# Attention's 32x32 products in six runs per token group instead of eight, with tiles in pairs and two PSUM banks each for scores and outputs

## The chip, the cores and the metric

One Trainium2 chip, and the kernel runs on one of its cores. The metric is the device time of one execution in microseconds (us), lower is better. The median of several executions is the number that counts. In the profile, PE is TensorE's matrix products, PEld its weight loads, DVE is VectorE, ACT ScalarE, POOL GpSimd and SP the engine that issues transfers.

## The reference

The input is x of 8 x 1024 tokens with 512 channels. Two branches read a layer norm of x, and their sum with x is the output:

```
xn  = layernorm(x)
qkv = xn @ W_qkv + b_qkv                   # 16 heads of 32 channels
q, k, v = heads of qkv;  q *= 32**-0.5;  k = softmax(k over its 32 channels)
attn = q @ k.T    for each token: 16 heads x 16 heads
out  = attn @ v   for each token: 16 heads x 32 channels
ffn  = ternary(w_down) applied to rms_norm(gelu(ternary(w_up) applied to rms_norm(xn)))
x + out + ffn
```

The attention mixes the heads of one token, not tokens. `ternary(w)` is sign(w) where |w| is over half of its mean magnitude, else 0.

## The kernel before

The 8192 tokens go through in 16 groups of 512 (`GT`), four tiles of 128 tokens (`TILES`) to a group. Group 0 and the last group are written out, and groups 1 to 14 are one hardware loop (`Fori`) on every engine. Each engine has its own program, and the order of work is the order in the code. Engines meet at semaphores: `wait_ge(sem, value)`.

TensorE's program of one group is `group` in the listing. For each tile n it makes K, Q and V (`project`, 12 products of 512 columns each, into the two banks `proj`) and four chunks of the up projection (`up`, 8 products of 512 columns each, for the whole group). Then come four tiles of the down projection (`down`, 32 products each, in eight pieces g). Between these stand the attention's small products:

- `scores(s, i)`: 64 calls, 16 "octets" of 8 tokens by 4 quadrants of the array. Each multiplies a 32x32 float32 block of `KT` with one of `QT` into the bank `sc`.
- `weigh(s, i)`: 64 calls that multiply the masked scores `af` with `VT` into the bank `ov`.

For tiles 0 to 2 both stand among the work of the next tile, and for tile 3 in the first tile of `down`. A stretch of small calls with no 512-column product inside is called a run here, so a group has eight runs of 64 calls. The profile shows each float32 32x32 call as two MATMUL records and two LDWEIGHTS records, so a run is 128 records of each kind.

VectorE turns the projections into the small layout (`k_turn`, `q_turn`, `v_turn`), masks the scores (`mask`), turns the outputs back (`out_turn`, two transposes), adds them to the residual (`add_x`), and closes each tile (`final`). It also does the low halves of the hidden activations (`h_parts`) and the partial sums of their squares (`h_squares`), which GpSimd adds up into `hacc` (`h_add`, L898). `turn_sums` (L357) reads `hacc` on TensorE in the first tile of `down`.

A wait whose value depends on the loop counter costs TensorE's issuing part instructions of its own (ALU_OP, EVENT_SEMAPHORE, FUSED_REGOPS). The profile lists them as PEldq, and does not count them as busy time.

Of the kernel before, what the change touches and what calls it, by code (L numbers as in the profile page):

```python
# [26 lines left out]
F32 = mybir.dt.float32  # L27
# [3 lines left out]
P = 128  # L31
# [27 lines left out]
def layer_kernel(nc, x, w_qkv, b_qkv, w_up, w_down, out):  # L59
# [17 lines left out]
    with ExitStack() as ctx:  # L77
# [6 lines left out]
        def sem(name):  # L84
# [46 lines left out]
            "KT": ((2, OCT, D), F32), "QT": ((2, OCT, D), F32), "VT": ((2, OCT, D), F32), "af": ((2, OCT, D), F32),  # L131
# [9 lines left out]
        sc = psum("sc", [P, OCT, D], F32)  # L141
        ov = psum("ov", [P, OCT, D], F32)


        w_banks = [tp[0][:].bitcast(F32), tp[1][:].bitcast(F32), sc[:].rearrange("p a b -> p (a b)"),
                   ov[:].rearrange("p n d -> p (n d)")]
# [102 lines left out]
        def _(pe):  # L249
# [62 lines left out]
            def scores(s, i):  # L312
                pe.wait_ge(consts_made, 4)
                pe.wait_ge(kT_ready, 4 * s + i + 1)
                pe.wait_ge(qT_ready, 4 * s + i + 1)
                wait_if_any(pe, af_ready, 4 * s + i)
                for n in range(OCT):
                    for q in range(4):
                        own = slice(D * q, D * (q + 1))
                        last = pe.matmul(sc[own, n], KT[own, i % 2, n], QT[own, i % 2, n], start=True, stop=True)  # L320
                last.then_inc(sc_done, 1)

            def weigh(s, i):
                pe.wait_ge(consts_made, 4)
                pe.wait_ge(af_ready, 4 * s + i + 1)
                pe.wait_ge(vT_ready, 4 * s + i + 1)
                wait_if_any(pe, o1_ready, 4 * s + i)
                for n in range(OCT):
                    for q in range(4):
                        own = slice(D * q, D * (q + 1))  # L330
                        last = pe.matmul(ov[own, n], af[own, i % 2, n], VT[own, i % 2, n], start=True, stop=True)  # L331
                last.then_inc(av_done, 1)
# [27 lines left out]
            def group(s, more, begun=False):  # L360

                for n in range(4):
# [4 lines left out]
                    if n >= 1:  # L367
                        scores(s, n - 1)
# [4 lines left out]
                    if n >= 1:  # L373
                        weigh(s, n - 1)
# [34 lines left out]
        def _(dve):  # L409
# [141 lines left out]
            def k_turn(s, i):  # L551
                dve.wait_ge(kn_ready, 4 * s + i + 1)
                wait_if_any(dve, sc_done, 4 * s + max(i - 1, 0))
                dve.transpose(KT[:, i % 2].rearrange("p n (g u) -> p g n u", u=2),
# [399 lines left out]
```

## Time and profile before

| | |
|---|---|
| median of 3 executions | 1629.63 us (1628.27 to 1630.41) |
| the profiled execution, its own time | 1628.89 us |
| its span, first to last instruction | 1627.2 us |
| PE busy | 1583.2 us, 97% |
| DVE, ACT, POOL busy | 65%, 44%, 21% |
| granted TensorE clock | 1.000 of full speed throughout |

The span is what the trace covers, and the profiled execution took 1.7 us more. One group takes TensorE about 97.8 us. A matrix product's busy time includes its way through the array, which overlaps the next product. So the distance from start to start tells what a product costs, not its mean duration.

### The profile page before, as it was taken

The page shows a single profiled execution, that of the slowest core. Times are in us where ns is not written, and L with a number is a line of the kernel's source. Part 1 is how long each engine was busy: PE and PEld are TensorE (multiplying, and loading weights), DVE is VectorE, ACT ScalarE, POOL GpSimd, SP SyncE. Part 2 cuts the span into 40 slices and gives each one's busy share as a digit, 9 for nine tenths or more (in the row PEclk, how much of TensorE's full clock was granted, in tenths as well). Part 3 has the DMA queues.
Part 4 walks back from the last instruction along what each step waited for, and adds up shares of the span by engine and source line. Part 5 has one row for each costly group of instructions (what it writes and reads, how often), then busy time and mean ns, then how long its engine had stood idle before and what let it go on. Part 6 is the DMA issues. An engine that isn't in the chain of part 4 may idle for free.

```text
span 1627.2 us, 53034 instructions
## 1 busy us (share of the span) xinstructions
PE 1583.2 (97%) x23136; PEld 791.9 (49%) x23136; DVE 1050.9 (65%) x1738; ACT 721.7 (44%) x884; POOL 344.9 (21%) x286
## 2 busy tenths in 40 slices
PE   1999999999999999999999999999999999999999
PEld 0654554545445454554545445454554545545454
DVE  6875775757567475775757667475775757667473
ACT  4852634526254351634526254351634526354351
POOL 2022131221312122121221312122121221312120
PEclk9999999999999999999999999999999999999999
DMA  8002001020210202001020110202001020110200
GB/s 329 2 28 53 28 22 39 24 54 28 48 35 2 54 28 54 28 20 36 28 54 28 46 36 2 54 28 54 28 16 40 28 54 28 39 43 2 53 3 27
DMA packets 84657, 65.25 MB, mean 40 GB/s; under 512 B 64848, under 2 KB 64848, under 8 KB 83920
## 3 DMA queue, kind: packets, MB, share of 16 engines
q1 hardware_dynamic: 84432, 61.62, 13.0%
q8 instruction: 218, 3.57, 0.9%
q14 instruction: 7, 0.06, 0.0%
HBM read 29.10 MB, written 16.78 MB: 28 GB/s over the span
## 4 chain that ended last, share of the span: by engine, by line
PE 97%; issue 1%; DVE 1%; ACT 0%; DMA 0%; POOL 0%; DVEq 0%
PE proj L290 31%; PE ud L308 28%; PE ud L347 27%; PE sc L320 5%; PE ov L331 5%; PE ud L357 0%; PE tp L265 0%; DMA x_next<-in_L_attn_x_dram 0%; ACT wdT L750 0%; DVE xf L524 0%; DVE parts L424 0%; PE sc L265 0%; PE ov L265 0%; DVE stats L482 0%; POOL root L875 0%
## 5 line engine op out<-in xcount | busy, mean ns | idle before, releaser
L290 PE MATMUL proj<-wq,xT 128*128 128x512 f16 x2304 | 531.5, 380 | 19.8 <-issue 19.5
L308 PE MATMUL ud<-xT,wuT 128*128 128x512 f16 x2048 | 473.8, 379 | 0.8 <-ACT region L782 0.8
L347 PE MATMUL ud<-wdT,region 128*128 128x512 f16 x2048 | 452.8, 379 | 0.0
L290 PEld LDWEIGHTS proj<-wq,xT 128*128 128x128 f16 x2304 | 221.0, 98 | 286.0 <-issue 28.5
L898 POOL TENSOR_TENSOR region<-region 128x512 f32<-128x512 f32 x112 | 160.0, 1429 | 812.6 <-DVE region L599 812.6
L347 PEld LDWEIGHTS ud<-wdT,region 128*128 128x128 f16 x2048 | 197.8, 98 | 231.8
L308 PEld LDWEIGHTS ud<-xT,wuT 128*128 128x128 f16 x2048 | 196.3, 98 | 233.2 <-ACT region L782 1.3
L782 ACT ACTIVATE region<-ud 128x512 f32<-128x512 f32 x256 | 152.6, 597 | 340.6 <-PE ud L308 339.9
L592 DVE SCALAR_TENSOR_TENSOR region<-region 128x1024 f16<-128x1024 f32 x128 | 156.8, 1225 | 188.4 <-ACT region L795 188.3
L530 DVE SCALAR_TENSOR_TENSOR region<-proj,ln,bias 128x512 f32<-128x512 f32 x192 | 141.6, 738 | 89.9 <-PE proj L290 89.9
L634 DVE SCALAR_TENSOR_TENSOR region<-ud,hn,region 128x512 f32<-128x512 f32 x64 | 48.0, 751 | 224.7 <-PE ud L347 224.1
L800 ACT ACTIVATE region<-region 128x512 f32<-128x512 f32 x64 | 40.4, 632 | 257.9 <-DVE region L541 257.9
L759 ACT CAST xs<-xf 128x512 f16<-128x512 f32 x60 | 35.6, 617 | 241.7 <-DVE xf L524 163.2
L795 ACT ACTIVATE region<-region 128x1024 f16<-128x1024 f32 x128 | 135.3, 1057 | 4.9
L788 ACT ACTIVATE region<-region 128x1024 f32<-128x1024 f32 x128 | 133.3, 1041 | 0.0
L888 POOL TENSOR_TENSOR region<-region,kinv 128x512 f32<-128x512 f32 x64 | 67.1, 1048 | 247.1 <-DVE kinv L549 247.1
L883 POOL TENSOR_TENSOR xs<-xf,xs 128x512 f16<-128x512 f32 x64 | 73.3, 1156 | 118.0 <-ACT xs L759 111.9
L320 PEld LDWEIGHTS sc<-region 32*32 32x32 f32 x8192 | 76.5, 104 | 30.1 <-issue 29.4
L331 PEld LDWEIGHTS ov<-region 32*32 32x32 f32 x8192 | 75.2, 104 | 27.1 <-issue 27.1
L320 PE MATMUL sc<-region 32*32 32x32 f32 x8192 | 84.9, 193 | 1.7 <-issue 1.7
L599 DVE TENSOR_TENSOR region<-region 128x512 f32<-128x512 f32 x128 | 85.2, 666 | 0.0
L782 ACT ACT_TABLE_LOAD x64 | 82.1, 1283 | 1.1
(102 smaller groups left out, 1055.8 us busy)
## 6 DMA issues: line engine op xcount, KB each, us to landing
x_next<-in_L_attn_x_dram SPq DMA_DIRECT2D x16, 1024.0 KB, 6.0
out_dram<-region SPq DMA_DIRECT2D x64, 256.0 KB, 2.2
region<-in_L_ffn_w_up_dram SPq DMA_DIRECT2D x4, 1024.0 KB, 17.7
region<-in_L_ffn_w_down_dram SPq DMA_DIRECT2D x4, 1024.0 KB, 14.8
region<-in_L_attn_W_qkv_dram SPq DMA_DIRECT2D x4, 768.0 KB, 9.1
xT<-xs SPq DMA_TRANSPOSE x60, 3.3
bias<-in_L_attn_b_qkv_dram SPq DMA_DIRECT2D x1, 768.0 KB, 12.3
```

The lines of the kernel that those rows point to most:

```text
L290: last = pe.matmul(proj[n % 2][:], xT[:, part, c, i * P:(i + 1) * P], wq16[:, wpart, c, col * C:(col + 1) * C], start=(k == 0), stop=(k == ...
L308: last = pe.matmul(ud[f % 2][:], wuT[:, c, f * P:(f + 1) * P], xT[:, part, c, :], start=(c == 0 and part == 0), stop=(c == CC - 1 and part ...
L320: last = pe.matmul(sc[own, n], KT[own, i % 2, n], QT[own, i % 2, n], start=True, stop=True)
L331: last = pe.matmul(ov[own, n], af[own, i % 2, n], VT[own, i % 2, n], start=True, stop=True)
L347: last = pe.matmul(ud[i % 2][:], hT[:, part, f, i * P:(i + 1) * P], wdT[:, f, :], start=(f == 0 and part == 0), stop=(f == FC - 1 and part ...
L530: dve.scalar_tensor_tensor(out=dst, in0=proj[n % 2][:], scalar=gain[:, i:i + 1], in1=bias[:, col], op0=ALU.mult, op1=ALU.add).then_inc(pro ...
L592: dve.scalar_tensor_tensor(out=dst[1], in0=hp, scalar=H_SCALE, in1=dst[0], op0=ALU.mult, op1=ALU.subtract).then_inc(hlo_ready, 1)
L599: dve.tensor_tensor(hpart[:, p % 2], hsq[:, 0], hsq[:, 1], ALU.add).then_inc(hpart_ready, 1)
L782: act.activation(hf[:, p % 2, (f % 2) * GT:(f % 2 + 1) * GT], ud[f % 2][:], ACT.Gelu, scale=1.0 / X_SCALE).then_inc(gelu_done, 1)
L788: act.activation(hsq.rearrange("p a b -> p (a b)"), hf[:, p % 2], ACT.Square).then_inc(hsq_ready, 1)
L795: act.activation(hT[:, 0, 2 * p:2 * p + 2].rearrange("p a b -> p (a b)"), hf[:, p % 2], ACT.Copy, scale=H_SCALE).then_inc(hhi_ready, 1)
L898: pool.tensor_tensor(hacc, hpart[:, 0] if p == 1 else hacc, hpart[:, p % 2], ALU.add).then_inc(hacc_ready, 1)
```

## The change

The four tiles of a group are taken as two pairs. There are now two score banks and two output banks: the old `sc` and `ov`, and the two banks `tp` that held transposes in the first part of the kernel. `KT`, `QT` and `VT` are kept for all four tiles. The small products of a pair are issued in three runs by the new function `run`:

- part 0: all scores of the pair's first tile, and 5 octets of its second
- part 1: the other 11 octets of the second tile's scores, and 10 octets of the first tile's outputs
- part 2: the other 6 octets of the first tile's outputs, and all outputs of the second

```diff
@@ TensorE
-            def scores(s, i):
-                pe.wait_ge(consts_made, 4)
-                pe.wait_ge(kT_ready, 4 * s + i + 1)
-                pe.wait_ge(qT_ready, 4 * s + i + 1)
-                wait_if_any(pe, af_ready, 4 * s + i)
-                for n in range(OCT):
+            def scores(s, i, octets):
+                if octets.start == 0:
+                    pe.wait_ge(consts_made, 4)
+                    pe.wait_ge(kT_ready, 4 * s + i + 1)
+                    pe.wait_ge(qT_ready, 4 * s + i + 1)
+                    wait_if_any(pe, af_ready, 4 * s + max(i - 1, 0))
+                for n in octets:
...
+            def weigh(s, i, octets):
+                if octets.start == 0:
+                    pe.wait_ge(consts_made, 4)
+                    pe.wait_ge(af_ready, 4 * s + i + 1)
+                    pe.wait_ge(vT_ready, 4 * s + i + 1)
+                    wait_if_any(pe, o1_ready, 4 * s + max(i - 1, 0))
...
+            def run(s, a, part):
+
+                if part == 0:
+                    scores(s, a, range(0, OCT))
+                    scores(s, a + 1, range(0, 5))
+                elif part == 1:
+                    scores(s, a + 1, range(5, OCT))
+                    weigh(s, a, range(0, 10))
+                else:
+                    weigh(s, a, range(10, OCT))
+                    weigh(s, a + 1, range(0, OCT))
...
-                    if n >= 1:
-                        scores(s, n - 1)
+                    if n == 2:
+                        run(s, 0, 0)
+                    if n == 3:
+                        run(s, 0, 2)
...
-                    if n >= 1:
-                        weigh(s, n - 1)
+                    if n == 2:
+                        run(s, 0, 1)
...
                         if i == 0 and g == 1:
-                            scores(s, 3)
+                            run(s, 2, 0)
                         if i == 0 and g == 5:
                             turn_sums(s)
                         if i == 0 and g == 7:
-                            weigh(s, 3)
+                            run(s, 2, 1)
+                        if i == 1 and g == 5:
+                            run(s, 2, 2)
@@ VectorE
...
-                    if n >= 1:
-                        out_turn(s, n - 1)
+                    if n == 3:
+                        out_turn(s, 0)
+                        add_x(s, 0)
+                        out_turn(s, 1)
+                        add_x(s, 1)
                     v_first(s, n)
                     v_turn(s, n)
                     h_squares(s, 2 * n)
-                    if n >= 1:
-                        add_x(s, n - 1)
-
+                    if n == 2:
+                        mask(s, 1)
                 h_parts(s, 7)
                 h_squares(s, 7)
                 if more:
                     ln_stats(s + 1, 0)
-                mask(s, 3)
+                mask(s, 2)
...
+                mask(s, 3)
+                out_turn(s, 2)
+                add_x(s, 2)
+                final(s, 1)
                 out_turn(s, 3)
-                final(s, 1)
                 add_x(s, 3)
```

`mask(s, 0)` moves into tile 2, behind `k_first`. The unshown lines give `KT`, `QT`, `VT` four places and pick the bank by `i % 2`.

TensorE's order in the loop, the end of the up projection and the first tile of `down` before the change. L308 is `up`, L347 `down`, L320 `scores`; a row without a count is one instruction.

```order
L308 MATMUL ud<-xT,wuT 128x512 x7
L338 REGISTER_ALU
L339 ISA [waits gelu_done]
L347 MATMUL ud<-wdT,region 128x512 [waits hlo_ready]
L347 MATMUL ud<-wdT,region 128x512 x3
L339 REGISTER_ALU
L347 MATMUL ud<-wdT,region 128x512 [waits hlo_ready]
L347 MATMUL ud<-wdT,region 128x512 x3
L320 MATMUL sc<-region 32x32 [waits qT_ready,af_ready,kT_ready,consts_made]
L320 MATMUL sc<-region 32x32 x63
L339 REGISTER_ALU
L347 MATMUL ud<-wdT,region 128x512 [waits hlo_ready]
```

The same place of the changed program, where L311 is `up`, L366 `down` and L324 `scores`; the bank `tp` is the second score bank.

```order
L358 ISA [waits gelu_done]
L366 MATMUL ud<-wdT,region 128x512 [waits hlo_ready]
L366 MATMUL ud<-wdT,region 128x512 x3
L358 REGISTER_ALU
L366 MATMUL ud<-wdT,region 128x512 [waits hlo_ready]
L366 MATMUL ud<-wdT,region 128x512 x3
L324 MATMUL sc<-region 32x32 [waits qT_ready,af_ready,kT_ready,consts_made]
L324 MATMUL sc<-region 32x32 x63
L324 MATMUL tp<-region 32x32 [waits qT_ready,af_ready,kT_ready,consts_made]
L324 MATMUL tp<-region 32x32 x19
```

What moved: the run has 84 calls, and a second set of waits now stands between its 64th and 65th call.

TensorE's next run in the changed program, at the end of the first tile of `down`. L337 is `weigh`.

```order
L366 MATMUL ud<-wdT,region 128x512 x3
L324 MATMUL tp<-region 32x32 x44
L337 MATMUL ov<-region 32x32 [waits vT_ready,o1_ready,af_ready,consts_made]
L337 MATMUL ov<-region 32x32 x39
L361 REGISTER_ALU
L366 MATMUL ud<-wdT,region 128x512 [waits ss_ready]
```

Before, 64 calls of `weigh` stood here with their waits ahead of them. Now 44 calls of `scores` come first and the waits stand inside the run.

VectorE's order in tile 3 of the changed program, from its `h_parts(6)` on (L615; L622 is `h_squares`, L628 and L631 are `out_turn`, L637 is `add_x`).

```order
L615 SCALAR_TENSOR_TENSOR region<-region 128x1024 [waits hhi_ready]
L628 STREAM_TRANSPOSE region<-ov 128x512 [waits o2_ready,av_done]
L631 STREAM_TRANSPOSE region<-region 128x512 [waits xo_ready,o1_ready]
L637 TENSOR_TENSOR region<-region 128x512 [waits o2_ready,res_ready]
L628 STREAM_TRANSPOSE region<-tp 128x512 [waits o2_ready,av_done]
L631 STREAM_TRANSPOSE region<-region 128x512 [waits xo_ready,o1_ready]
L637 TENSOR_TENSOR region<-region 128x512 [waits o2_ready,res_ready]
L552 REGISTER_ALU [waits v1_ready]
L553 SCALAR_TENSOR_TENSOR region<-proj,ln,bias 128x512 [waits proj_done]
```

Before, one such pair of transposes stood ahead of the V projection's exit, and one `add_x` behind it.

## Rows read from the trace of the kernel before

**Rows 1.** The page: span, engines' busy time, chain that ended last

```profile
span 1627.2 us, 53034 instructions
...
PE 1583.2 (97%) x23136; PEld 791.9 (49%) x23136; DVE 1050.9 (65%) x1738; ACT 721.7 (44%) x884; POOL 344.9 (21%) x286
...
PE 97%; issue 1%; DVE 1%; ACT 0%; DMA 0%; POOL 0%; DVEq 0%
```

**Rows 2.** Timeline of PE, one group: start, length, line, tiles, records

```profile
698.98 1.90 PE L308 MATMUL ud<-xT,wuT 128*128 128x512 f16 x8
700.71 2.75 PE L290 MATMUL proj<-wq,xT 128*128 128x512 f16 x12
703.30 1.89 PE L308 MATMUL ud<-xT,wuT 128*128 128x512 f16 x8
705.12 1.29 PE L331 MATMUL ov<-region 32*32 32x32 f32 x128
706.34 2.76 PE L290 MATMUL proj<-wq,xT 128*128 128x512 f16 x12
708.94 3.62 PE L308 MATMUL ud<-xT,wuT 128*128 128x512 f16 x16
712.40 1.89 PE L347 MATMUL ud<-wdT,region 128*128 128x512 f16 x8
714.22 1.10 PE L320 MATMUL sc<-region 32*32 32x32 f32 x106
715.56 0.38 PE L320 MATMUL sc<-region 32*32 32x32 f32 x22 [0.24 <-issue]
715.88 3.63 PE L347 MATMUL ud<-wdT,region 128*128 128x512 f16 x16
719.34 0.60 PE L357 MATMUL ud<-ident,region 128*128 128x128 f32 x4
```

**Rows 3.** Timeline of PE up to 705.6 us, then up to 706.1 us

```profile
705.12 0.66 PE L331 MATMUL ov<-region 32*32 32x32 f32 x54
...
705.12 1.16 PE L331 MATMUL ov<-region 32*32 32x32 f32 x114
```

**Rows 4.** Waiting instructions of L315 and L202 on TensorE, ns min/median/max

```profile
L315 PEldq EVENT_SEMAPHORE  x64: 51/51/51, 72.3 to 1592.2; - x64
...
L202 PEldq EVENT_SEMAPHORE  x205: 51/51/102, 70.6 to 1598.6; - x103
```

**Rows 5.** The same waits, and L339's, between 711 and 712.2 us

```profile
L315 PEldq EVENT_SEMAPHORE  x1: 51/51/51, 711.7 to 711.7; - x1
...
L202 PEldq EVENT_SEMAPHORE  x1: 51/51/51, 711.8 to 711.8; - x1
...
L339 PEldq FUSED_REGOPS  x1: 37/37/37, 711.5 to 711.5; - x1
```

**Rows 6.** The page's DMA queues: packets, MB, share of 16 engines

```profile
q8 instruction: 218, 3.57, 0.9%
```

**Rows 7.** Short windows; last two columns: DMA share, GB/s (0 or one packet)

```profile
699.10:699.20 0.10, 0.10 (x1) 0.00 (x0) 0.10 (x1) 0.10 (x1) 0.00 (x0) 1.00 0.66 164
704.40:704.50 0.10, 0.10 (x2) 0.08 (x1) 0.10 (x1) 0.00 (x0) 0.00 (x0) 1.00 0.55 164
704.50:712.80 8.30, 8.30 (x162) 4.23 (x160) 6.84 (x10) 3.35 (x5) 0.48 (x1) 1.00 0.00 0
712.80:712.90 0.10, 0.10 (x2) 0.07 (x1) 0.04 (x1) 0.10 (x1) 0.10 (x1) 1.00 0.73 164
...
419.40:419.50 0.10, 0.10 (x2) 0.08 (x1) 0.00 (x0) 0.10 (x1) 0.10 (x1) 1.00 0.66 164
```

**Rows 8.** Timeline of PE around 420 us, the same run of an earlier group

```profile
420.33 1.10 PE L320 MATMUL sc<-region 32*32 32x32 f32 x106
421.94 0.38 PE L320 MATMUL sc<-region 32*32 32x32 f32 x22 [0.50 <-issue]
```

**Rows 9.** Timeline of VectorE and of GpSimd, end of tile 3

```profile
708.09 0.71 DVE L605 STREAM_TRANSPOSE region<-ov 128x512 f32<-128x512 f32 x1
708.83 0.71 DVE L608 STREAM_TRANSPOSE region<-region 128x512 f32<-128x512 f32 x1
...
712.16 0.68 DVE L614 TENSOR_TENSOR region<-region 128x512 f32<-128x512 f32 x1
714.37 1.22 DVE L592 SCALAR_TENSOR_TENSOR region<-region 128x1024 f16<-128x1024 f32 x1 [1.53 <-ACT region L795]
...
716.28 1.27 POOL L898 TENSOR_TENSOR region<-region 128x512 f32<-128x512 f32 x1 [2.31 <-DVE region L599]
```

More of the change, by code:

```diff
@@ L140, in layer_kernel, with as_tiles @@
         tp = [psum(f"tp{n}", [P, 2 * GT], F16) for n in range(2)]
[L141 to L146, printed above, removed]
+        def as_tiles(bank):
+            return bank[:].bitcast(F32).rearrange("p (n d) -> p n d", n=OCT)
+        sc = [psum("sc", [P, OCT, D], F32)[:], as_tiles(tp[0])]
+        ov = [psum("ov", [P, OCT, D], F32)[:], as_tiles(tp[1])]
+        w_banks = [tp[0][:].bitcast(F32), tp[1][:].bitcast(F32), sc[0].rearrange("p a b -> p (a b)"),
+                   ov[0].rearrange("p n d -> p (n d)")]
         w_max, up_sums, dn_sums = parts[:, 0:CC], parts[:, 5:9], parts[:, 9:13]
@@ L318, in scores @@
                     for q in range(4):
                         own = slice(D * q, D * (q + 1))
[L320 to L328, printed above, removed]
+                        last = pe.matmul(sc[i % 2][own, n], KT[own, i, n], QT[own, i, n], start=True, stop=True)
@@ L329, in weigh @@
+                if octets.stop == OCT:
+                    last.then_inc(sc_done, 1)
+            def weigh(s, i, octets):
[4 more added lines that the diff above has]
+                    wait_if_any(pe, o1_ready, 4 * s + max(i - 1, 0))
+                for n in octets:
                     for q in range(4):
                         own = slice(D * q, D * (q + 1))
-                        last = pe.matmul(ov[own, n], af[own, i % 2, n], VT[own, i % 2, n], start=True, stop=True)
@@ L332, in weigh @@
-                last.then_inc(av_done, 1)
+                        last = pe.matmul(ov[i % 2][own, n], af[own, i % 2, n], VT[own, i, n], start=True, stop=True)
+                if octets.stop == OCT:
+                    last.then_inc(av_done, 1)
+            def run(s, a, part):
[8 more added lines that the diff above has]
+                    weigh(s, a + 1, range(0, OCT))
@@ L552, in k_turn @@
                 dve.wait_ge(kn_ready, 4 * s + i + 1)
-                wait_if_any(dve, sc_done, 4 * s + max(i - 1, 0))
-                dve.transpose(KT[:, i % 2].rearrange("p n (g u) -> p g n u", u=2),
+                wait_if_any(dve, sc_done, 4 * s)
+                dve.transpose(KT[:, i].rearrange("p n (g u) -> p g n u", u=2),
                               kr.rearrange("p g (n u) -> p g n u", u=2)).then_inc(kT_ready, 1)
@@ L562, in q_turn @@
                 dve.wait_ge(proj_out, 12 * s + 3 * i + 2)
-                wait_if_any(dve, sc_done, 4 * s + max(i - 1, 0))
-                dve.transpose(QT[:, i % 2].rearrange("p n (h u) -> p h n u", u=2),
+                wait_if_any(dve, sc_done, 4 * s)
+                dve.transpose(QT[:, i].rearrange("p n (h u) -> p h n u", u=2),
                               qr.rearrange("p h (n u) -> p h n u", u=2)).then_inc(qT_ready, 1)
@@ L575, in v_turn @@
                 dve.wait_ge(v1_ready, 4 * s + i + 1)
[L576 to L577 removed]
+                wait_if_any(dve, av_done, 4 * s)
+                dve.transpose(VT[:, i].rearrange("p n (a b) -> p n a b", b=2),
                               v1.rearrange("p (g n u) -> p n g u", g=HEADS, u=2)).then_inc(vT_ready, 1)
@@ L641, in group @@
                     k_first(s, n)
+                    if n == 2:
+                        mask(s, 0)
                     if n >= 1:
-                        mask(s, n - 1)
                         h_squares(s, 2 * n - 1)
@@ L654, in group @@
                     h_squares(s, 2 * n)
-                    if n >= 1:
-                        add_x(s, n - 1)
+                    if n == 2:
+                        mask(s, 1)
                 h_parts(s, 7)
```

8 lines of the change are left out of this document (3 added, 5 removed).

## The prediction, made before the changed kernel ran

> **What bounds the kernel now.** I read the page first. PE is busy 97% of the span, and 97% of the chain that ended last is PE [rows 1]. No other engine reaches two thirds. The granted clock was full in every window read (1.00, third column from the end) [rows 7]. So the time is TensorE's own sequence, and only what changes the distance from one TensorE instruction to the next can move it. The timeline of one group shows these distances [rows 2]. Eight products of 512 columns take 1.73 us from start to start (698.98 to 700.71), twelve take 2.59 us (700.71 to 703.30), so one is 0.216 us. There are no gaps between them.
>
> A run is dearer than its products. Ahead of a run the eight `up` products take 1.82 us (703.30 to 705.12), 0.09 more. The run itself lasts 1.22 us to the next wide product (705.12 to 706.34), and the twelve behind it take 2.60, 0.01 more. That makes 1.32 us a run. Inside a run, 60 records start in 0.5 us [rows 3], 8.33 ns each, and 128 of them make 1.07 us. The other 0.25 us is paid once per run, at the way in and out.
>
> Two things of the small products also matter. First, they are the only place where TensorE's issuing part is the limit: a wide product gives it 216 ns for two instructions, a small record only 8.33 ns. Second, one run per loop group stops in the middle. After 106 records nothing starts for 0.24 us in one group, and for 0.50 us in another, put down to "issue" and to no semaphore [rows 2, 8].
>
> **What that stop is.** The page has a DMA queue that carries nothing but instructions: 218 packets, 3.57 MB, which is 16,384 bytes a packet [rows 6]. With 53,034 instructions in the program [rows 1] that is 243 a packet, so I take 256 a packet, the rest being blocks fetched twice at the loop's branches. In the windows one such packet starts at 712.8 to 712.9 us, none starts in the 8.3 us before it, and the stopped run goes on at 715.56, 2.7 us after it. In the other group it starts at 419.4 to 419.5 and the run goes on at 421.94, 2.5 us after [rows 7, 2, 8]. So TensorE had run out of instructions, and a block is usable 2.4 to 2.7 us after its packet starts.
>
> When is a block asked for? I number TensorE's instructions from the start of the loop: 2 for a wide product, 4 for a small call, 1 for a wait or register instruction. The stopped run starts at 2,148 and stops at 2,148 + 2 x 106 = 2,360. With block edges every 256 from there, two edges are 2,104 and 1,848. The packets that start at 704.4 and 699.1 [rows 7] fit one rule: a packet starts about 1.05 us after TensorE's execution is 307 instructions short of the edge. For 2,104 that is 1,797, or 15 instructions and 1.6 us ahead of the run that starts at 705.12: 704.6. For 1,848 that is 1,541, 46 instructions into the run one earlier: 699.0. Only 2,360 breaks the rule: its packet should have started at 707.3 and started at 712.8. There the issuing part stood at the wait of L339 until 711.5 [rows 5], and the lead was lost. So one block ahead is fetched, not more.
>
> **The change part by part.**
>
> Two runs fewer a group: 2 x 0.25 = 0.51 us by the unrounded distances, over 16 groups **-8.2 us**. The number of records does not change.
>
> Waits inside the runs: each of the six runs now has one set of waits in its middle, and the order shows it. A set is two EVENT_SEMAPHORE instructions of 51 ns each [rows 4], which start 0.1 us apart even when nothing holds them [rows 5]. At the head of a run they are hidden, since wide products are queued behind which the issuing part is microseconds ahead. In a run's middle it has no lead: 8.33 ns a record is its own pace. Nothing in this trace shows such a wait inside a run. From below, it costs nothing if the issuing part had a lead. From above, it is two starts of 0.1 us, 0.21. I take the first start plus most of the second's 51 ns and what follows: 0.17 us. It is nearer to the upper end because no lead is visible in rows 3. Five of six in each of 14 loop groups (the sixth is counted below), and six in the two outer groups: 82 x 0.17 = **+13.9 us**.
>
> Instruction blocks: before, a run is 256 instructions, exactly a block, so the 307 instructions of lead always began ahead of it, at wide products. Now a run is 338 or 354 instructions. A run that starts a little before the point 307 short of an edge, and still reaches the edge, asks for the block while it is already consuming at full pace. The run then needs it (307 instructions at 4.17 ns) 1.3 us later, and the packet needs 1.05 + 2.4 to 2.7 = 3.45 to 3.75 us. Where are the edges now? The code ahead of the loop has two wait instructions fewer, so the edges in the loop move by 2, to 2,106 and 2,362, and so on by 256. The runs of a loop group start at 318, 715, 1,139, 1,632, 2,034 and 2,421.
>
> - The fifth, at 2,034, holds 2,362, 328 instructions in. Its point of asking is 2,055, 0.1 us after the run's start. The block comes at 0.1 + 3.6 = 3.7 us, and at the normal pace the run would be there at 1.4 to 1.5 us. It stands still, with ten instructions of the run left, and the run is 2.2 us longer. The set of waits in it is inside this.
> - The fourth, at 1,632, follows the same held wait as before (L358), and its edge 1,850 is 218 instructions in, where before it was 212. The old stop stays: no change.
> - The second asks in the run too (point 775), but its edge 1,082 lies 14 wide products behind the run: 3.0 us more, enough. The first, third and sixth ask at wide products.
>
> 14 x 2.2 = **+30.8 us**. In group 0, four of the six runs fall near such an edge by the same count, and I take **+5 us** (0 to 8).
>
> What VectorE delivers: two more transposes and one more `add_x` (0.71, 0.71 and 0.68 us [rows 9]) now stand ahead of the partial sums that `turn_sums` needs. Before, GpSimd's last sum ended at 717.55 and L357 started at 719.34 [rows 9, 2], 1.8 us to spare. VectorE had 1.5 us of idle time ahead of L592, which takes most of the 2 us. The last sum then comes 0.5 us later from the end of the sixth `up` pair, and TensorE is there 0.9 us sooner, since a run of 1.3 us is gone between them and another is 0.4 longer. 0.4 us is left: no cost, if barely. The mask of tile 3 stands behind `final(s, 0)`, and `down` has 24 more products (5.2 us) ahead of the run that reads it, so it is in time as well.
>
> The sum: -8.2 + 13.9 + 30.8 + 5 = +41.5. On the profiled execution's 1628.89 that is 1670.4, and the median of before is 0.7 higher: **1671 us**.
>
> A rule of the Trainium skill speaks against the largest term. The page "Runtime: NRT & Kernel Launch", section "Instruction fetch mechanics", says that instructions are refilled in 16 KiB blocks of 256, that an engine holds 32 KiB (TensorE by its first sentence 128 KiB), and that the cost of crossing a block is mostly hidden. The block size agrees with rows 6. With 128 KiB, 2,048 instructions, no run could outpace the fetch, and by that rule the sum would be 1637 us. With two blocks held it would be as I have it. The stop in rows 2 and 8 speaks for two.
>
> **The rivals.**
>
> - Blocks come in time: the stop of rows 2 has its only cause in the held wait, and a long run has more lead than I count. For it: the stop stands only behind L339. Against it: packets never start earlier than one block ahead. Then 1628.9 - 8.2 + 96 x 0.17 = 1637, and the median 1638.
> - The waits cost nothing but the block stop is real: 1671 - 14 = 1657.
> - Neither costs anything: the gain at the way in and out is all that is left. 1629.6 - 8.2 = 1621.4, faster. It decides by the price of one set of waits: below 0.51 / 6 = 0.085 us, with no new stop, the change wins. For it: such waits are free everywhere in the trace of before. Against it: none of them stood in a run.
> - VectorE becomes late for `turn_sums`. If the 0.4 us are a whole microsecond too few, 0.6 x 16 = 10 us come on top: 1681.
>
> **How the numbers follow.** Main case with both costs 0.62, with the late VectorE 0.02 more; blocks in time 0.15; waits free 0.06; neither 0.09; and 0.06 for waits of 0.05 to 0.11 us without new stops, which ends within 0.2% of before (3.3 us, about what a measurement of this kernel can tell). The main case's own range is 1655 to 1681: 0.05 to 0.21 us a set is -10 to +3, 2.0 to 2.5 us a stop is -3 to +4, group 0 is -5 to +3. To hold 8 in 10 the range reaches down to the case of blocks in time: 1636 to 1681. Faster by over 0.2%: 0.10. Within it: 0.06. Slower: 0.84.
>
> **What the profile after would show.** The fifth run of a loop group, in the last piece of the first tile of `down`, stops at about its 164th record for some 2 us, put down to "issue", and a packet of the instruction queue starts 1.0 to 1.2 us after the run's start. Each run has a gap of 0.15 to 0.2 us at its change of tile (after 128, 88 and 48 records). The way in and out stays 0.25 us. No semaphore wait of PE on VectorE or GpSimd. The prediction is wrong if the fifth run goes through, above all if packets are seen to start earlier than the rule says, or if the edges lie elsewhere: a shift of some 30 instructions moves the stop to another run or off all of them.

## The result, and the profile after

| | before | after |
|---|---|---|
| median of 4 runs, us | 1628.95 (1627.75 to 1630.41) | 1709.14 (1704.68 to 1714.43) |
| profiled execution, us | 1628.89 | 1704.68 |

The ratio is 1.0492 (95% interval 1.048 to 1.0505): 80 us slower, where 41.5 were forecast. 1709 lies outside the range of 1636 to 1681; the sign is right and the size is not.

The page of the changed kernel, in the lines of [rows 1] and [rows 6]:

```profile
span 1702.9 us, 53026 instructions
...
PE 1604.4 (94%) x23136; PEld 806.1 (47%) x23136; DVE 1078.5 (63%) x1738; ACT 721.9 (42%) x884; POOL 340.6 (20%) x286
...
q8 instruction: 218, 3.57, 0.9%
...
issue 72%; POOL 13%; PE 12%; DVE 1%; ACT 1%; POOLq 0%; DMA 0%; DVEq 0%; ACTq 0%
```

The chain is no longer PE. It goes through GpSimd and through time in which no semaphore is waited for. The chain of waits of PE names the places (us in total, times, longest):

```profile
PE ov L337 <- issue: 26.7, 15, 2.3
PE proj L293 <- issue: 24.4, 13, 19.5
...
PE ud L376 <- POOL region L927: 14.9, 15, 1.4
```

The first line is the forecast stop. The second is 19.5 us at the start of the program, as before (18.9), and twelve gaps at the loop's branch. The third is a semaphore wait that the prediction said would not come; before, L357, the same instruction, had none. One loop group in PE's timeline, with columns as in [rows 2]:

```profile
813.05 1.29 PE L324 MATMUL sc<-region 32*32 32x32 f32 x128
814.48 0.54 PE L324 MATMUL tp<-region 32*32 32x32 f32 x40
814.95 1.90 PE L311 MATMUL ud<-xT,wuT 128*128 128x512 f16 x8
...
853.85 0.66 PE L376 MATMUL ud<-ident,region 128*128 128x128 f32 x4 [1.02 <-POOL region L927]
...
856.16 0.95 PE L324 MATMUL tp<-region 32*32 32x32 f32 x88
857.08 0.83 PE L337 MATMUL ov<-region 32*32 32x32 f32 x75
860.09 0.25 PE L337 MATMUL ov<-region 32*32 32x32 f32 x5 [2.19 <-issue]
860.28 5.35 PE L366 MATMUL ud<-wdT,region 128*128 128x512 f16 x24
...
883.80 2.76 PE L293 MATMUL proj<-wq,xT 128*128 128x512 f16 x12 [0.56 <-issue]
```

128 records should take 1.07 us from 813.05; the next one starts at 1.43, so the set of waits at the change of tile costs a good part of 0.36 in this group, where a block edge falls on the same place too. The fifth run starts at 856.16, does 88 + 75 = 163 records and stands still. A packet of the instruction queue starts 1.1 us into it (columns as in [rows 7]), and the run goes on 2.8 us after that:

```profile
857.20:857.30 0.10, 0.10 (x27) 0.10 (x26) 0.00 (x0) 0.00 (x0) 0.10 (x1) 1.00 0.88 164
```

From the starts of all records, averaged over the 14 loop groups, a group grew from 97.86 to 102.36 us. The way in and out is the time from the start of the last wide product ahead of a run to the start of the first one behind it, less 216 ns for that product and 8.33 ns for each record. The gap at the branch is the distance between the starts of the two products around it, 0.22 us of which are the product's own:

| term, us a loop group | measured |
|---|---|
| six ways in and out (0.27 each) for eight (0.245 each) | -0.33 |
| six sets of waits, 0.149 each | +0.89 |
| the fifth run's stop | +2.10 |
| L376 waits for GpSimd | +1.15 |
| first, fourth and sixth run beyond that, less the old stop of [rows 2] (0.30) | +0.26 |
| gap at the loop's branch (0.39 to 0.73) | +0.34 |
| slow clock behind the fifth run, in one group of 14 | +0.1 |

That is 4.5 us in the sum. Group 0 grew by 9.4 us and the last by 2.8, and group 0 starts 0.5 later; 14 x 4.5 + 12.7 = 75.7, the difference of the two spans. The other runs of the changed kernel were up to 10 us longer than the profiled one, with a granted clock of 0.992 to 0.995 in place of 0.998.

Why L376 waits is seen on the three other engines. ScalarE's last square waits for VectorE, VectorE's last sum of squares takes 1.59 us beside a GpSimd operation of 2.18 us, and GpSimd's last sum ends at 853.8:

```profile
849.57 1.22 DVE L615 SCALAR_TENSOR_TENSOR region<-region 128x1024 f16<-128x1024 f32 x1
850.86 1.59 DVE L622 TENSOR_TENSOR region<-region 128x512 f32<-128x512 f32 x1
...
849.68 1.06 ACT L817 ACTIVATE region<-region 128x1024 f32<-128x1024 f32 x1 [2.25 <-DVE region L622]
...
849.73 2.18 POOL L927 TENSOR_TENSOR region<-region 128x512 f32<-128x512 f32 x1 [12.64 <-DVE region L622]
852.53 1.26 POOL L927 TENSOR_TENSOR region<-region 128x512 f32<-128x512 f32 x1 [0.63 <-DVE region L622]
...
L817 ACT ACTIVATE region<-region 128x1024 f32<-128x1024 f32 x128 | 133.5, 1043 | 36.3 <-DVE region L622 36.3
```

The last row is the page's, for all squares (busy, mean ns, idle before): they wait 36.3 us in all, and waited 0.0 before. In [rows 9] VectorE had waited for ScalarE instead. The mean of the sum of squares rose from 666 to 781 ns.

### The profile page after: what moved, and what is told of

Same layout as the page of the kernel before. It is cut to its first block, busy times and chain, and to the rows that moved or that the text cites. A ratio compares the mean times of both kernels' runs of the same rounds, so it can differ in the third digit from the quotient of the medians.

```text
span 1702.9 us, 53026 instructions
## 1 busy us (share of the span) xinstructions
PE 1604.4 (94%) x23136; PEld 806.1 (47%) x23136; DVE 1078.5 (63%) x1738; ACT 721.9 (42%) x884; POOL 340.6 (20%) x286
## 3 DMA queue, kind: packets, MB, share of 16 engines
q8 instruction: 218, 3.57, 0.9%
## 4 chain that ended last, share of the span: by engine, by line
issue 72%; POOL 13%; PE 12%; DVE 1%; ACT 1%; POOLq 0%; DMA 0%; DVEq 0%; ACTq 0%
POOL region L927 7%; PE ud L366 4%; PE proj L293 4%; PE ud L311 3%; POOL xs L912 3%; POOL region L917 1%; POOL hn L908 1%; POOL root L904 1%; PE ov L337 0%; PE tp L337 0%; PE tp L324 0%; PE tp L268 0%; DMA x_next<-in_L_attn_x_dram 0%; DVE xf L547 0%; ACT wdT L779 0%
## 5 line engine op out<-in xcount | busy, mean ns | idle before, releaser
L311 PE MATMUL ud<-xT,wuT 128*128 128x512 f16 x2048 | 473.7, 379 | 0.8 <-ACT region L811 0.8
L366 PE MATMUL ud<-wdT,region 128*128 128x512 f16 x2048 | 458.6, 381 | 0.0
L927 POOL TENSOR_TENSOR region<-region 128x512 f32<-128x512 f32 x112 | 156.4, 1396 | 832.4 <-DVE region L622 832.4
L311 PEld LDWEIGHTS ud<-xT,wuT 128*128 128x128 f16 x2048 | 197.6, 98 | 236.1 <-ACT region L811 1.3
L366 PEld LDWEIGHTS ud<-wdT,region 128*128 128x128 f16 x2048 | 197.2, 98 | 230.9 <-issue 4.1
L615 DVE SCALAR_TENSOR_TENSOR region<-region 128x1024 f16<-128x1024 f32 x128 | 156.7, 1224 | 178.5 <-ACT region L824 178.4
L817 ACT ACTIVATE region<-region 128x1024 f32<-128x1024 f32 x128 | 133.5, 1043 | 36.3 <-DVE region L622 36.3
L622 DVE TENSOR_TENSOR region<-region 128x512 f32<-128x512 f32 x128 | 100.0, 781 | 1.2
L337 PE MATMUL ov<-region 32*32 32x32 f32 x4096 | 51.0, 194 | 26.8 <-issue 26.7
L337 PEld LDWEIGHTS ov<-region 32*32 32x32 f32 x4096 | 43.2, 105 | 43.5 <-issue 41.9
```

Source lines behind the costliest of these rows:

```text
L311: last = pe.matmul(ud[f % 2][:], wuT[:, c, f * P:(f + 1) * P], xT[:, part, c, :], start=(c == 0 and part == 0), stop=(c == CC - 1 and part ...
L366: last = pe.matmul(ud[i % 2][:], hT[:, part, f, i * P:(i + 1) * P], wdT[:, f, :], start=(f == 0 and part == 0), stop=(f == FC - 1 and part ...
L615: dve.scalar_tensor_tensor(out=dst[1], in0=hp, scalar=H_SCALE, in1=dst[0], op0=ALU.mult, op1=ALU.subtract).then_inc(hlo_ready, 1)
L622: dve.tensor_tensor(hpart[:, p % 2], hsq[:, 0], hsq[:, 1], ALU.add).then_inc(hpart_ready, 1)
L817: act.activation(hsq.rearrange("p a b -> p (a b)"), hf[:, p % 2], ACT.Square).then_inc(hsq_ready, 1)
L927: pool.tensor_tensor(hacc, hpart[:, 0] if p == 1 else hacc, hpart[:, p % 2], ALU.add).then_inc(hacc_ready, 1)
```

## Experiments

The theory: a run stops where an edge of a 256-instruction block falls badly in it; a set of waits in a run costs 0.15 us; L376 is VectorE's order. The rivals: the stop belongs to the run's place, its waits or its banks; the gap in a run belongs to the change of tile. A shift by n puts n instructions ahead of TensorE's first product. All times are medians of 4 to 10 executions. The kernel before took 1630.9 to 1631.2 beside these runs and 1628.95 beside the change, so a difference of these kernels from the 1709 of the change is not known to better than 2 us.

| kernel | us | ratio (95%) |
|---|---|---|
| before, shift 16 | 1630.80 | 1.000 (0.999 to 1.001) |
| before, shift 32 | 1642.78 | 1.007 (1.006 to 1.009) |
| before, waits in the middle | 1657.64 | 1.016 (1.014 to 1.018) |
| changed, shift 224 | 1691.17 | 1.037 (1.035 to 1.039) |
| changed, shift 140 | 1781.75 | 1.095 (1.091 to 1.099) |
| changed, waits ahead | 1726.46 | 1.057 (1.055 to 1.060) |
| changed, waits ahead, shift 84 | 1682.22 | 1.032 (1.030 to 1.034) |
| changed, VectorE order 1 | 1702.10 | 1.044 (1.043 to 1.046) |
| changed, VectorE order 2 | 1697.27 | 1.039 (1.037 to 1.042) |
| all together, first | 1669.96 | 1.025 (1.022 to 1.028) |
| all together, second | 1653.67 | 1.014 (1.013 to 1.016) |

### Moving the edges alone

The same edit with n = 16, 8 (before) and 112, 70 (changed); each product is two instructions and stands in time in which TensorE is idle:

```
             pe.wait_ge(consts_made, 4)
+            for _ in range(n):
+                pe.matmul(ud[0][:, 0:P], ident[:], ident[:], start=True, stop=True)
             for i in range(TILES):
                 turn_x(i)
```

> The changed kernel, with 112 matmuls on the identity ahead of the first transpose, in TensorE's idle time at the start. They are 224 instructions and move every block edge by that much; nothing else is changed. Theory: in the loop group no run then holds an edge whose block is asked for too late, the stop of 2.07 us in the fifth run goes and no other comes; group 0 keeps some 5.7 us of stops and the last group some 3. In all 29 us less: 1680. Rival (the stop is made by the fifth run's place, by what its wait waits for or by the set of waits in it): it stays where it is, and the time is 1709 within 2 us.

> The changed kernel, with 70 matmuls on the identity ahead of the first transpose, 140 instructions. Theory: now three runs of each loop group hold an edge that is asked for just after their start, and stops add up to 6.7 us a group in place of 2.2: 59 us more, 1768 (1755 to 1775), the first kernel of these that is slower than the change by the place of its edges alone. Rival (edges do not matter): 1709 within 2 us.

The first run of a group of the changed kernel with shift 224, where it stops, and its fifth run, which does not; then the longest waits with shift 140:

```profile
607.62 0.31 PE L324 MATMUL tp<-region 32*32 32x32 f32 x13
608.86 0.44 PE L324 MATMUL tp<-region 32*32 32x32 f32 x27 [0.93 <-issue]
...
651.43 0.88 PE L337 MATMUL ov<-region 32*32 32x32 f32 x80
```

```profile
PE tp L337 <- issue: 57.1, 28, 2.6
PE tp L324 <- issue: 25.5, 14, 2.4
```

That the place of the edges makes the stops is shown: with shift 224 the fifth run goes through in every loop group (x80 in one piece), and with shift 140 three other runs of each stop, 42 times in all. Nothing but the number of instructions ahead of the loop differs between 1691 and 1782 us. The rule for the size was not right. Shift 224 gave 18 us, not 29: the first run of each group now stops for 1.03 us after 141 records. By my rule the packet with its block should start 1.3 us ahead of the run. It starts between 0.3 us ahead of the run's start and 0.35 us behind it, so it is asked for only about 1 us ahead, where the edge before it falls just behind the run's head. Shift 140 cost 73 us, not 59. Its stops came to the 6.7 us a group that were expected. Beyond them, wide products behind the stops ran at the lower clock, which cost 2.6 us a group in place of 0.1, and the wait at L376 went, which had cost 1.15.

> The kernel before, with 16 matmuls on the identity ahead of the first transpose, where TensorE stands idle for 15 us anyway. They do no work of the kernel; they are 32 instructions, so that every edge between two blocks of 256 instructions comes 32 instructions earlier in what follows. Theory (one block ahead is fetched, and a stop comes only where an edge falls badly in a run): the edge behind the held wait of L339 is then 32 instructions nearer to the run's start, its block is asked for before the hold, and the stop of 0.2 to 0.5 us in the last run of each loop group is gone: 4 to 5 us less, about 1624.5. Rival (the stop belongs to the wait of L339 and not to the place of an edge): no change, 1629.

> The kernel before, with 8 matmuls on the identity ahead, a shift by 16 instructions in place of 32. The shift by 32 took the stop behind L339 away (0.3 us a group) but brought a stop in the first product series behind the loop's branch (an edge 24 instructions behind it) and 0.6 us more at the branch. Theory: half the shift keeps the first edge far enough from the branch, and still takes the stop behind L339 away: 1625 to 1628. Rival (what the branch costs goes with the place of the last edge, and any shift costs it): 1632 to 1640.

```profile
PE proj L290 <- issue: 33.1, 27, 19.1
```

The line is of the kernel before with shift 32; 19.1 of its 33.1 us are the start of the program. The run behind L339 with shift 16, then with shift 32:

```profile
322.26 1.04 PE L320 MATMUL sc<-region 32*32 32x32 f32 x98
323.60 0.45 PE L320 MATMUL sc<-region 32*32 32x32 f32 x30 [0.30 <-issue]
...
620.86 0.97 PE L320 MATMUL sc<-region 32*32 32x32 f32 x90
622.14 0.53 PE L320 MATMUL sc<-region 32*32 32x32 f32 x38 [0.31 <-issue]
```

The stop moved with the edge: from the 106th record [rows 2] to the 98th and the 90th, which is 16 and 32 instructions. So it belongs to the edge and not to the wait of L339 alone. But it did not go, as the theory said. It comes in 6 or 7 of 14 groups in place of all, and costs 0.16 us a group in the mean in place of 0.30. Both shifts gave that back elsewhere. With 32 the first edge lies 24 instructions behind the loop's branch, and the twelfth product stands for 0.51 us; the gap at the branch grew by 0.62, with 16 by 0.24. So 32 is 12 us slower and 16 changes nothing.

The traces also show what makes the branch dearer here. Two passes of the branch with shift 16, in windows from 3.5 us ahead of the last product's start to 0.5 behind it (columns as in [rows 7]):

```profile
347.90:351.90 4.00, 4.00 (x21) 1.69 (x19) 0.05 (x1) 0.00 (x0) 0.00 (x0) 1.00 0.07 24
445.40:449.40 4.00, 3.84 (x18) 1.57 (x16) 0.12 (x1) 0.00 (x0) 0.00 (x0) 1.00 0.61 148
```

In the first, 47 packets of data start and the gap is 0.24 us; in the second, 1467 start and it is 1.11. Within this one program, the eight passes with under 250 packets have a mean gap of 0.47 us, and the five with over 1400 have 0.98. The kernel before has 32 to 137 packets there, and with shift 32 it has 752 to 1405, where the last transpose of the next input is issued 5.9 us ahead of the next group in the mean and not 6.7. Why it comes later is open.

### The waits in a run

> The changed kernel, with the waits of each run's second tile moved ahead of the run, so that no wait instruction stands between its products. All data of both tiles are long there by then, so nothing is waited for longer. Theory (a set of waits inside a run costs what the gap at the change of tile shows, 0.155 us): 6 sets in each of 16 groups, 96 x 0.155 = 15 us less, 13 to 16 with what lies inside the stop of the fifth run, so 1694 to 1696; the block edges move by 3 instructions only and the stop of the fifth run stays. Rival (the gap belongs to the change of tile or of the banks written, not to the waits): 1709, no change.

```
-    (in scores and weigh, at octets.start == 0: the set of waits)
     def run(s, a, part):
+        pe.wait_ge(consts_made, 4)
+        if part == 0: kT_ready, qT_ready >= 4 * s + a + 2, af_ready >= 4 * s + a
+        else:         af_ready, vT_ready >= 4 * s + a + part, o1_ready two less
```

> The kernel before with one more set of waits in the middle of each of its eight runs, after 64 of 128 records, for data that are there already; nothing else. Theory (a set of waits inside a run costs 0.15 us, whatever the run): 8 x 16 x 0.149 = 19 us more, 1650 (1648 to 1653 with what a shift of edges by 14 instructions does to the stop behind L339). Rival (the cost in the changed kernel lies in the change of tile or of bank at that place): no change, 1631.

```
                 for n in range(OCT):
+                    if n == OCT // 2:
+                        (the same set of waits again)
                     for q in range(4):
```

The kernel with the waits ahead, its first and its fifth run in one group; then a run of the kernel before with waits in the middle:

```profile
617.19 1.27 PE L319 MATMUL sc<-region 32*32 32x32 f32 x127
619.65 0.18 PE L319 MATMUL sc<-region 32*32 32x32 f32 x1 [1.20 <-issue]
...
664.54 0.21 PE L327 MATMUL ov<-region 32*32 32x32 f32 x2 [1.87 <-issue]
```

```profile
617.31 1.46 PE L341 MATMUL ov<-region 32*32 32x32 f32 x128
...
84.28 1.35 PE L341 MATMUL ov<-region 32*32 32x32 f32 x128
```

The price of a set is settled from both sides. Its removal takes the undisturbed second run from 2036 to 1887 ns and the third from 2103 to 1954, 149 each (from the last wide product ahead of the run to the first behind it). Its addition, in runs that change neither tile nor bank there, makes each of them 174 ns longer, 1393 in place of 1219: 22 us in all. The change of tile alone costs what is between them, about 26 ns. Another 6.5 us came at the branch (913 packets beside it in the mean) and 2 in the first run, where edges moved, and some 3 went with the old stop. So 1658 where 1650 was expected.

The last row is of group 0 in the same kernel, where one of the four waits of the set falls away. Such a set is one EVENT_SEMAPHORE instruction and not two, and the run is only 63 ns longer than without it. In the changed kernel the second and third run of group 0 have a set of three waits too, and it costs 0.04 us there in place of 0.149. The last group is written out as well, but has all four waits, and pays 0.149. So most of the price hangs on the second instruction.

And yet the kernel without the waits is 17 us slower than the change, not 14 faster. Three instructions fewer ahead of the loop bring an edge from 5 instructions ahead of the first run to 2 ahead, onto its waits, and the packet of the next block, which started 4.5 to 4.9 us ahead of the run, now starts within 0.5 us of its start. The run stops for 1.38 us in every loop group. The fifth run stops 0.17 us longer, and behind it products run at the lower clock in 7 of 14 groups, 0.8 us a group. The expectation named the three instructions by which the edges move, and took them for harmless.

> The changed kernel with its waits ahead of the runs and with 42 matmuls on the identity ahead of the first transpose, 84 instructions. The runs before this one taught where a run is hurt: a stop of 2.1 to 2.5 us where its second block of instructions begins 307 or more instructions behind its start, and one of 0.5 to 1.5 us where it begins 254 to 306 behind it. With this shift no run of a loop group has an edge in the first band and one (the second run, 286 behind) has one in the second; the last group has two stops. Theory: 1.38 + 2.25 us of stops and 0.9 us of slow clock behind them go in each of 14 loop groups, some 4 to 5 come in the last group: 1726 - 63 + 5 - 4 = 1664, and 1684 if the second run stops for 1.4 us. Rival (edges explain only part of what moved between the kernels so far, the rest being waits at the loop's branch): 1690 to 1700.

```profile
PE ud L376 <- POOL region L929: 20.4, 15, 1.6
PE ov L327 <- issue: 8.2, 15, 1.0
PE ud L366 <- issue: 4.0, 10, 0.6
```

Measured 1682. That is near the upper of the two values expected, but by luck: 1684 had the second run stop for 1.4 us, and it stopped for 0.1 in the mean. In the loop the first, third and fourth run take 1887 or 1954 ns with nothing in them, and the sixth too in 12 groups of 14; no stop of 2 us is left. What stays is 1.5 us at L376, 0.78 us in the fifth run, whose second block begins 250 behind its start, up to 0.4 in the second, 0.25 us a group at a product 21 instructions behind the third and 0.41 at one 22 behind the sixth (an edge close behind a run hurts as well, which neither rule had), and three stops of 1.0 to 2.2 us in the last group.

### VectorE

> The changed kernel with three operations of VectorE moved: the first tile's sum with the input and the second tile's transpose and sum stand behind the last squares and the third mask, and no longer ahead of them. TensorE's program is untouched, so its blocks and waits are the same. Theory (the sums for the transposes of L376 are late because VectorE does this work first): the wait at L376, 1.15 us a group longer than a transpose's start needs, goes, 17 to 18 us less, about 1691; the two squares no longer take 1.6 us beside GpSimd. Rival (something else holds L376, or another wait takes its place, such as the last mask or the branch): less than 5 us change, 1704 to 1709.

```
-                        add_x(s, 0); out_turn(s, 1); add_x(s, 1)     (n == 3)
...
                 h_parts(s, 7); h_squares(s, 7)
+                mask(s, 2); add_x(s, 0); out_turn(s, 1); add_x(s, 1)
                 ln_stats(s + 1, 0)
```

> The changed kernel with VectorE's second half in another order: behind the last squares come the third mask, the first sum with the input, the statistics and the sum of squares, then the first final and the fourth mask, and only then the second tile's transpose and sum; the last two normalisations come earlier. TensorE's program is untouched. Theory 1 (the sixth run of a group varies by 0.2 to 0.3 us because the issuing part is held at its head by the fourth mask, which comes just in time): with the mask earlier the sixth run takes 2.10 us every time, 3 to 4 us less in all. Theory 2 (the branch of the loop is dearer than before because the transposes of the next input run beside its two blocks): with them 3 to 4 us earlier, the gap at the branch goes from 0.73 towards 0.4 us, 4 us less. The wait at L376 stays away as in the kernel with three operations moved, and so does the slow clock behind the fifth run. Together 1702 - 8 = 1694. Rival (neither holds): 1702.

```
+  behind h_squares(s, 7): mask 2, add_x 0, ln_stats, sum_squares, ln_var, ln_scale, h_gains,
+  final 0, mask 3, normalise 0 1, out_turn 1, add_x 1, out_turn 2, add_x 2,
+  normalise 2, final 1, normalise 3, out_turn 3, add_x 3, final 2, final 3
```

The changed kernel with the first order at L376 and in the fifth run:

```profile
647.51 0.60 PE L376 MATMUL ud<-ident,region 128*128 128x128 f32 x4
...
653.19 0.25 PE L337 MATMUL ov<-region 32*32 32x32 f32 x5 [1.68 <-issue]
```

With the second order, products behind the fifth run, then three windows (two behind the run, one around the branch); and below them windows of the changed kernel itself at the same two places:

```profile
651.39 7.04 PE L366 MATMUL ud<-wdT,region 128*128 128x512 f16 x24
...
651.40:654.60 3.20, 3.20 (x14) 1.21 (x10) 3.11 (x7) 1.13 (x2) 0.44 (x1) 0.59 0.03 5
654.60:658.30 3.70, 3.70 (x16) 1.47 (x14) 2.28 (x2) 0.01 (x1) 1.83 (x2) 0.89 0.23 74
877.10:881.60 4.50, 4.50 (x23) 2.04 (x21) 0.56 (x1) 0.00 (x0) 0.00 (x0) 1.00 0.07 22
```

```profile
860.30:865.50 5.20, 5.20 (x29) 2.25 (x24) 1.96 (x4) 1.14 (x2) 2.27 (x2) 1.00 0.07 24
879.30:883.80 4.50, 3.94 (x19) 1.57 (x17) 0.52 (x1) 0.00 (x0) 0.00 (x0) 1.00 0.44 111
```

The wait at L376 is VectorE's order: it is gone in all groups, 1.18 us each with its follower. Yet the kernel took 1702 us where 1691 was expected, and its loop group is as long as that of the change, 102.38 us against 102.36. The 24 products behind the fifth run take 7.04 us where they took 5.35, at a granted clock of 0.59, the lower level (1.2 GHz) for most of that window. In the mean over the loop groups the lower clock costs 1.2 us with the first order (slow in 11 of 14 groups) and 1.5 with the second (13 of 14), against 0.1 in the changed kernel (1 of 14). The stop is the same with the first order and 0.15 us longer with the second; what went is the 1 us in which TensorE had waited at L376, nearly 4 us ahead of the stop. So the wait was worth less than its length. That the two hang together is seen in both orders, but not why, and the pause does not always spare the clock: with the waits ahead of the runs TensorE waited at L376 as well, and the products behind the fifth run were slow in 7 groups.

The branch, theory 2, is shown, and agrees with the two passes above. In the changed kernel the transposes of the next input (share of the DMA engines 0.44) run beside the two instruction blocks that the branch needs; with the second order they are over (0.07), and the gap falls from 0.73 to 0.29 us. Theory 1 has fallen: the sixth run takes 2.25 us with either order, though the second has the fourth mask done 5.4 us ahead of the run in place of 2.5.

### All together

> All that is known put together: the waits ahead of the runs, the three operations of VectorE moved behind the last squares, the shift by 84 instructions, and in the last group 20 idle wait instructions between products to keep its runs clear of edges. Theory: the kernel above less 1.15 us a group for L376 and less 4 us in the last group: about 1642, or 1622 where the second run goes through and the branch costs what it did before; it beats the change by 65 us or more. Rival (the costs do not add up, each hides another): above 1665.

> Waits ahead of the runs, VectorE's order as in the kernel beside it, a shift by 80 instructions, and idle wait instructions between products (4 in each loop group, 24 in the last) that move the later runs against the edges. The kernel before this one stood for 1.63 us a group at the first product behind the fifth run, for the sum of squares on VectorE, which is now ahead of the statistics' arithmetic; and its group 0 stopped for 2.2 us in the sixth run. Theory: 1670 - 14 x 1.6 - 14 x 0.3 to 0.6 (branch, sixth run) - 5 (first and last group) = 1633 to 1637; so even with all that is known taken away it comes only to the time of the kernel before, since 0.5 us a group saved by fewer runs is eaten by what is left at the second and fifth run and at the branch. Rival: the run that is left over is free, and it ends below 1626; or the costs move again, above 1650.

```
 in up(), ahead of a product, in the named number of places:
+    pe.wait_ge(consts_made, 4)
+    pe.wait_ge(consts_made, 4)
```

Waits of the first, then of the second:

```profile
PE ud L369 <- DVE hn L646: 23.6, 15, 1.7
```

```profile
PE ov L331 <- DVE region L634: 6.6, 14, 0.5
```

1670 and 1654: in both the rival's value came true. The first traded L376 for a wait of 1.63 us for the sum of squares, which stood behind the moved work. The second took that away, and 0.5 us appeared in the sixth run for the second tile's transpose, now too late, and 0.5 in the second run, whose second block begins 290 behind its start. The gap at the branch is 0.89 us there, 0.49 more than before, with 1262 packets beside it in the mean, though VectorE has its second order: the last transpose is issued 5.4 to 5.9 us ahead of the next group there, against 6.8 to 8.2 with the second order alone. A loop group takes 98.8 us, against 97.9 before. No version beat the kernel before. With both halves of a microsecond gone a group would stand level with it, by this sum; all that six ways in and out can save against eight is 0.33 us a group, 5 us in all.

## Why the prediction was wrong

It missed by 39 us because of one step that was wrong and several that were missing. The two largest costs it named, the fifth run's stop and the waits inside the runs, came as it said, by the mechanism it gave.

- **In and out.** Forecast -8.2 us from 0.25 us a run. Measured 0.27 for a run of two tiles, so 16 x 0.33 = -5.3.
- **Waits inside the runs.** Forecast 0.17 us a set, 82 sets apart from those inside stops, +13.9; measured 0.149, +14.3 for all 96 (0.3 less with the cheaper sets of group 0).
- **The fifth run.** Forecast a stop of 2.2 us at about the 164th record, with the packet 1.0 to 1.2 us after the start. Measured 2.10 at the 164th, packet at 1.1: 29 us of 30.8. By the Trainium skill ("Runtime: NRT & Kernel Launch", "Instruction fetch mechanics") crossing a block is mostly hidden. The 16 KiB block agrees with the 3.57 MB in 218 packets. The 1637 us that the prediction worked out for 128 KiB held needed this stop to be absent, and it came. That it is hidden holds in this case for most edges among wide products. In a long run the edge cost nothing in some places (the first, third and fourth run with the waits ahead and shift 84) and up to 2.6 us a group in others (the sixth run with shift 140).
- **"0.4 us is left: no cost, if barely".** This is the step that failed: VectorE for `turn_sums`. The sum counted durations on VectorE and TensorE, and took VectorE's idle 1.5 us for slack. It did not count that ScalarE's square waits for `hpart_ready` behind the two transposes, nor that the sum of squares then runs beside GpSimd and takes 1.59 us in place of 0.65. In its place came 1.15 us a group, 17 us. It was a rival at 10 us with a chance of 0.02.
- **Group 0.** Forecast +5 (0 to 8) of stops. Measured 2.3, 2.2 and 3.0 in the first, fourth and sixth run, 7.5, and 9.4 with waits and L376.
- **Missing: the branch.** Two normalisations stand behind the moved VectorE work, so their transposes meet the branch's blocks (995 packets in place of 106 in the mean): 14 x 0.34 = 5 us.
- **Missing: the first, fourth and sixth run**, 0.11, 0.24 and 0.22 us a group beyond records and waits, less the old stop: 4 us. For the first it is its edge, on the very set of waits. For the sixth it is open: an earlier mask does not help, and with the shift by 84, where its edge lies at 119 in place of 198 to 203 instructions, it is all but gone.
- **The rule of 307 instructions** held for the fifth run and failed at a run's head, as shift 224 and the waits ahead showed. It had no part in the miss itself, but it made two expectations wrong. One reading does not follow from it: the third and the sixth run have their edges at 1,338 and 2,618, so by the rule they ask at 1,031 and 2,311, inside the second and the fifth run, and not at wide products. Their packets started 4.3 us and 3.8 us ahead of the run or more, so both blocks were there in time.

The terms as measured are -5.3 + 14.3 + 29.4 for the first three, 7.5 for group 0, 17 for L376, 5 for the branch, 4 for the other runs, and 2.4 for lower clock, a late start and the last group's 0.5: 74 of the 75.7 us of the profiled execution. Another 4 us of the median are the other executions, at a lower granted clock.

The range failed as the sum did: its upper end of 1681 allows 10 us, for the sizes of the named terms or for a late VectorE, but not for both, and nothing for work that TensorE's own path does not show.

## What to carry to other kernels

Count the instructions of a dense stretch of small products against the 256 of a block. A stretch of 256, as before, never stopped for more than 0.8 us here. Of six stretches of 338 or 354, some stopped in every placement that was tried, and three instructions fewer ahead of them made 1.3 us a pass. When an experiment adds or removes a few instructions, look for stops elsewhere before crediting the edit. And when work moves on an engine with slack, follow the whole chain through the other engines to the next reader, with the longer durations that two engines at once have in the trace, and what DMA traffic moves with it.

## What the runs showed that I had not expected

- The same program with 224 or with 140 instructions ahead of its first product differs by 90 us, 5%.
- Taking away a 1.18 us idle wait gave 0 us a loop group, since the products behind a later 2 us stop then ran mostly at 1.2 GHz (granted clock 0.59 in the window read).
- An edge 21 or 22 instructions behind a run also costs, 0.25 and 0.41 us a group.
- A set of four waits inside a run costs 0.149 us, and a set of three 0.04.
- Beside some 1000 other DMA packets the gap at the loop's branch was 0.50 to 0.99 us in the changed kernel, and 0.22 to 0.51 with 0 to 65 packets under VectorE's second order. The same program with shift 16 shows both: 0.47 us in the mean where few packets run beside it, and 0.98 where many do.
